# Recurrent scan on one core: the layer input gathered over two column tiles, its row sum taken by TensorE, and the stage behind the scan double buffered

### Which function is being tuned?

```python
def step(carry, tok):
    slots, St = carry
    q = tok @ sb_wq + sb_bq
    a = softmax(einsum('bd,bnd->bn', q, slots) / scale)
    read = einsum('bn,bnd->bd', a, slots)
    slot_out = read @ sb_wo + sb_bo
    wr = tok @ sb_ww + sb_bw
    g = sigmoid(a)[..., None]
    slots = (1 - g) * slots + g * (a[..., None] * wr[:, None, :])
    xh = tok @ p_win + p_bin
    ba = softmax((xh @ b_wq + b_bq) @ b_keys.T / scale)
    bindings = einsum('bn,bnd->bd', ba, slots)
    xh = xh + bindings @ bp_w + bp_b          # layer one's input
    for l in range(2):
        qkv = xh @ dn_wqkv[l] + dn_bqkv[l]
        # q, k, v of 4 heads of 16; k normalized; beta = sigmoid(...)
        Sk = einsum('bhij,bhj->bhi', St[l], kh)
        St[l] += (beta[..., None] * (vh - Sk))[..., None] * kh[:, :, None, :]
        o = einsum('bhij,bhj->bhi', St[l], qh)
        xh = layer_norm(xh + o @ dn_wo[l] + dn_bo[l])
    g2 = sigmoid(ba)[..., None]
    slots = (1 - g2) * slots + g2 * (ba[..., None] * xh[:, None, :] @ sup_w + sup_b)
    return (slots, St), slot_out + xh @ op_w + op_b
y = scan(step, ...)                           # 128 tokens
out = layer_norm(y) @ ow + ob
```

### Which lines change?

In the scan, the 16 matmuls over the base write alternately to the two 64-partition halves of a new `XT_` in another bank, and the weights that read it (`w_q0`, `from_x`) are stacked twice, so that their product adds the halves. The live rows are multiplied by `kap_b` (`kap` spread over the sequences) on TensorE, also alternating; `w3` and its sums on VectorE are gone. The biases that a row of ones in `xhT` carried are now added by VectorE (`b_q0`) and by four matmuls with `from_b`. The token's part of `XT_` no longer stands behind the wait for `u_ready`. `multipliers` is taken out of `query` and runs ahead of the wait for `E_`. In `scan_outputs` every buffer and bank between the engines is doubled, and each engine takes up the next group before it ends the one at hand.

```diff
-        XT_, XO_, U_ = bank[0][0:H, 0:B], bank[0][0:H, 32:32 + B], bank[0]
+        XT_, XO_, U_ = bank[6][:, 0:B], bank[0][0:H, 32:32 + B], bank[0]
...
+                step(pool.memset(turn_b[:, :], 0.0))
+                step(pool.memset(last_row[:, :], 0.0))
+                step(pool.memset(last_row[H:H + 1, :], 1.0))
+                step(pool.memset(first[:, :], 0.0))
+                step(pool.memset(first[0:1, :], 1.0))
...
+                    pe.matmul(bank[7][B * j:B * j + B, 64:64 + QB], last_row[:, :], w_qkv[:, 0, j, :], start=True, stop=True)
...
-                pe.matmul(bank[7][0:H + 1, 0:J * QB + 2 * H], turn_x[:, :], right[:, :], start=True, stop=True).then_inc(S["mixed_x"], 1)
+                pe.matmul(bank[7][:, 0:J * QB + 2 * H], turn_x[:, :], right[:, :], start=True, stop=True).then_inc(S["mixed_x"], 1)
+                pe.matmul(bank[4][:, 0:J * QB + 2 * H], turn_b[:, :], right[:, :], start=True, stop=True).then_inc(S["mixed_b"], 1)
+                pe.matmul(bank[5][:, 0:J * QB], twice[:, :], w_qkv[0:H, 0, :, :].rearrange("h j e -> h (j e)"), start=True, stop=True).then_inc(S["doubled"], 1)
...
-                def rows_of_xo(t, tau):
+                def rows_of_xo(c, t, tau):
                     j = tau % J
                     pe.wait_ge(S["xs_ready"], t + 1)
                     pe.matmul(XO_, xs[0:B, :], core.ident[0:B, 0:B], start=True, stop=True).then_inc(S["xoT_in_psum"], 1)
+                    if tau == 0:
+                        pe.wait_ge(S["base_p_ready"], c * 2 + 3)
+                    for h in range(2):
+                        pe.matmul(XT_[H * h:H * h + H, :], in_rep[tau % 4][:, Z.XH:Z.XH + H], eighth[:, :], start=True, stop=False)
+                    for b in range(J):
+                        pe.matmul(bank[2][B * b:B * b + B, 0:QB + 2 * H], first[:, :], from_b[:, b, :], start=True, stop=False)
                     pe.wait_ge(S["w2K_ready"], t + 1)
                     for h in range(2):
                         mm = pe.matmul(WK_[64 * h:64 * h + 64, :], w2K[0:B, :], alternate[:, h, :], start=True, stop=True)
...
-                        rows_of_xo(t, tau)
-                        pe.wait_ge(S["u_ready"], t + 1)
-                        pe.matmul(XT_, in_rep[tau % 4][:, Z.XH:Z.XH + H], quarter[:, :], start=True, stop=False)
-                        if tau == 0:
-                            pe.wait_ge(S["base_p_ready"], c * 2 + 3)
+                        rows_of_xo(c, t, tau)
                         pe.wait_ge(S["w2K_T_ready"], t + 1)
                         for p in range(B // 2):
-                            pe.matmul(XT_[:, 2 * p:2 * p + 2], base_p[:, p, :], w2K_T[:, 2 * p:2 * p + 2], start=False, stop=False)
-                        pe.wait_ge(S["w3_ready"], t + 1)
-                        pe.matmul(XT_, w3[:, :], same_b[:, 0:B], start=False, stop=True).then_inc(S["xhT_in_psum"], 1)
+                            half = slice(H * (p % 2), H * (p % 2) + H)
+                            pe.matmul(XT_[half, 2 * p:2 * p + 2], base_p[:, p, :], w2K_T[:, 2 * p:2 * p + 2], start=False, stop=False)
+                        pe.wait_ge(S["kap_ready"], t + 1)
+                        pe.wait_ge(S["row_p_ready"], t + 1)
+                        for i in range(live(tau)):
+                            half = slice(H * (i % 2), H * (i % 2) + H)
+                            row = row_p[:, i, :] if i else in_rep[tau % 4][:, Z.WRP:Z.WRP + H]
+                            mm = pe.matmul(XT_[half, :], row, kap_b[:, i, :], start=False, stop=i >= live(tau) - 2)
+                        mm.then_inc(S["xhT_in_psum"], 1)
                         pe.wait_ge(S["xhT_ready"], t + 1)
                         for j in range(J):
-                            mm = pe.matmul(bank[1][B * j:B * j + B, 0:QB], xhT[:, :], w_qkv[:, 0, j, :], start=True, stop=True)
+                            mm = pe.matmul(bank[1][B * j:B * j + B, 0:QB], xhT[:, :], w_q0[:, j, :], start=True, stop=True)
                         mm.then_inc(S["qkv_in_psum"], 1)
                         for j in range(J):
-                            pe.matmul(bank[2][B * j:B * j + B, 0:QB + 2 * H], xhT[:, :], from_x[:, j, :], start=True, stop=False)
+                            pe.matmul(bank[2][B * j:B * j + B, 0:QB + 2 * H], xhT[:, :], from_x[:, j, :], start=False, stop=False)
...
-                        act.copy(xhT[0:H, :], XT_).then_inc(S["xhT_ready"], 1)
+                        act.copy(xhT[:, :], XT_).then_inc(S["xhT_ready"], 1)
...
+                    def multipliers(tau):
+                        step(mul(prod_y[:, :, :], xh_rows[:, :, :], over_n(col(tau, Z.SQ), CH // J)))
+                        step(total(mult[:, 2::2], prod_y[:, :, :]))
+
                     def query(t, tau):
                         last = live(tau)
                         step.tick(mul(prod_e[:, KEEP, :], coefs[:, KEEP, :], l0[:, tau, :]))
-                        step(mul(prod_y[:, :, :], xh_rows[:, :, :], over_n(col(tau, Z.SQ), CH // J)))
-                        step(total(mult[:, 2::2], prod_y[:, :, :]))
                         dve.wait_ge(S["mult_ready"], t + 1)
                         mul(prod_e[:, 1:last, :], coefs[:, 1:last, :], mult[:, 1:last].unsqueeze(2).to_broadcast([P, last - 1, N])).then_inc(S["part_ready"], 1)
...
-                        step(dve.tensor_tensor_reduce(junk[:, :], gabn[:, :], col(tau, Z.BA), -0.25, 0.0, ALU.mult, ALU.add, cwr[:, :]))
-                        dve.wait_ge(S["row_p_ready"], t + 1)
-                        step(mul(prod_c[:, 1:last, :], row_p[:, 1:last, :], kap[:, 1:last].unsqueeze(2).to_broadcast([P, use, H])))
-                        step(total(part3[:, :], prod_c[:, 1:last, :].rearrange("p i d -> p d i")))
-                        stt(out=w3[:, :], in0=col(tau, Z.WRP), scalar=cwr[:, :], in1=part3[:, :], op0=ALU.mult, op1=ALU.add).then_inc(S["w3_ready"], 1)
+                        step(dve.tensor_tensor_reduce(junk[:, :], gabn[:, :], col(tau, Z.BA), -0.25, 0.0, ALU.mult, ALU.add, kap[:, 0:1]))
+                        mul(kap_b[:, 0:last, :], same_b[:, 0:B].unsqueeze(1).to_broadcast([P, last, B]), kap[:, 0:last].unsqueeze(2).to_broadcast([P, last, B])).then_inc(S["kap_ready"], 1)
...
+                        if tau < CH - 1:
+                            dve.wait_ge(loaded[(tau + 1) % 4], (c * 4 + (tau + 1) // 4) * 64 + 64)
+                            dve.wait_ge(S["row_p_ready"], t + 1)
+                            multipliers(tau + 1)
                         for l in range(Z.L):
                             if l == 0:
                                 dve.wait_ge(S["qkv_in_psum"], t + 1)
-                                dve.tensor_copy(qkv[:, :], E_).then_inc(S["qkv_ready"], 1)
+                                add(qkv[:, :], E_, b_q0[:, :]).then_inc(S["qkv_ready"], 1)
...
                                     step(ins)
-                                    dve.wait_ge(loaded[(tau + 1) % 4], (c * 4 + (tau + 1) // 4) * 64 + 64)
                                     query(t + 1, tau + 1)
...
+
+                def reads_of(g):
+                    n = g % 2
+                    pe.wait_ge(loaded[n], 64 * (g // 2 + 1))
+                    pe.wait_ge(S["kd_ready"], g + 1)
+                    if g > 1:
+                        pe.wait_ge(S["rT_ready"], g - 1)
+                    for b in range(GB):
+                        ps = R_[n][:, b * P:(b + 1) * P]
+                        pe.matmul(ps, wr[n][:, b, :], ka[n][:, b, :], start=True, stop=False)
+                        pe.matmul(ps, ur[n][:, b, :], kb[n][:, b, :], start=False, stop=False)
+                        mm = pe.matmul(ps, sup_b[:, :], kd[n][:, b, :], start=False, stop=True)
+                    mm.then_inc(S["rT_in_psum"], 1)
+
+                def outputs_of(g):
+                    n = g % 2
+                    pe.wait_ge(S["rT_ready"], g + 1)
+                    pe.wait_ge(S["xT_ready"], g + 1)
+                    if g > 1:
+                        pe.wait_ge(S["centred"], g - 1)
+                    for b in range(GB):
+                        pe.matmul(Y_[n][:, b * P:(b + 1) * P], rT[n][:, b, :], wo[:, :], start=True, stop=False)
+                        mm = pe.matmul(Y_[n][:, b * P:(b + 1) * P], xT[n][:, b, :], op_w[:, :], start=False, stop=True)
+                    mm.then_inc(S["y_in_psum"], 1)
+
+                def project(g):
+                    n = g % 2
+                    pe.wait_ge(S["y_ready"], g + 1)
+                    for b in range(GB):
+                        mm = pe.transpose(YT_[n][:, b * P:(b + 1) * P], y[n][:, b, :], core.ident[:, :])
+                    mm.then_inc(S["yT_in_psum"], 1)
+                    pe.wait_ge(S["yT_ready"], g + 1)
+                    if g > 1:
+                        pe.wait_ge(S["out_read"], g - 1)
+                    for b in range(GB):
+                        mm = pe.matmul(O_[n][:, b * P:(b + 1) * P], yT[n][:, b, :], ow[:, :], start=True, stop=True)
```

(162 more changed lines are left out.)

19 lines of the change are left out of this document (11 added, 8 removed).

### What does the profiler show before the change?

The page is one execution under the profiler, slowest core; times in us unless marked ns, Lnnn a source line. Parts: engine busy times, 40 slices in busy tenths (PEclk is TensorE's granted clock), DMA queues, the critical chain, the costliest instruction groups (busy, mean ns, idle before and its releaser), DMA issues. The chain is left out here.

```text
span 6188.4 us, 88847 instructions
## 1 busy us (share of the span) xinstructions
PE 3472.8 (56%) x24498; PEld 2586.1 (42%) x24499; DVE 3468.9 (56%) x12848; ACT 1421.9 (23%) x5876; POOL 538.3 (9%) x625
## 2 busy tenths in 40 slices
PE   6771009993335656555565655656555658415870
PEld 4541006772224444444444444444444436314650
DVE  3336314554537868687786877868687244450111
ACT  2211003331212222222222222222222144201220
POOL 0000660004610000000000000000000000012012
PEclk8885559996655555555555555555555577658995
DMA  5002122223210010101001010010101100003431
GB/s 172 21 0 78 46 72 78 77 77 103 93 45 14 17 26 14 29 14 27 16 16 28 16 27 16 15 28 14 29 14 27 55 3 0 1 18 100 133 111 31
DMA packets 357807, 263.33 MB, mean 43 GB/s; under 512 B 92452, under 2 KB 310741, under 8 KB 355349
## 3 DMA queue, kind: packets, MB, share of 16 engines
q1 hardware_dynamic: 341031, 225.31, 12.9%
q0 software_dynamic: 16384, 33.59, 1.8%
HBM read 161.64 MB, written 97.62 MB: 42 GB/s over the span
## 5 line engine op out<-in xcount | busy, mean ns | idle before, releaser
L1435 PE MATMUL banks<-scan_prod_e,scan_same_b 128*128 128x64 f32 x1728 | 402.1, 425 | 215.1 <-DVE scan_prod_e L1642 215.1
L1435 PEld LDWEIGHTS banks<-scan_prod_e,scan_same_b 128*128 128x128 f32 x1728 | 378.1, 330 | 290.5 <-DVE scan_prod_e L1642 290.5
L1499 PE MATMUL banks<-scan_w2K_T,scan_base_p 128*64 128x2 f32 x4096 | 454.8, 246 | 0.0
L1499 PEld LDWEIGHTS banks<-scan_w2K_T,scan_base_p 128*64 128x64 f32 x4096 | 452.4, 227 | 0.0
L1986 POOL MEMSET mha_head<- 128x8 f32 x1 | 0.1, 104 | 3249.4 <-POOLq L80 3249.4
L1490 PE MATMUL banks<-ident,scan_aK 32*64 32x16 f32 x512 | 50.7, 272 | 411.7 <-DVE scan_aK L1642 411.7
L1454 PE MATMUL banks<-ident,scan_no 32*16 32x32 f32 x2048 | 77.6, 230 | 307.3 <-DVE scan_no L1768 307.3
L1490 PEld LDWEIGHTS banks<-ident,scan_aK 32*64 32x64 f32 x512 | 37.2, 199 | 441.9 <-DVE scan_aK L1642 421.1
L2458 DVE COPY experts_y<-banks 128x256 f32<-128x256 f32 x64 | 27.2, 425 | 325.5 <-PE banks L2416 325.5
L842 PE MATMUL banks<-w_up,experts_xT 128*128 x576 | 208.8, 444 | 0.3 <-DVE experts_xT L881 0.3
L642 POOL DMA_INDIRECT dispatched<-dispatch_stage,dispatch_put x192 | 197.3, 1028 | 57.4 <-issue 57.4
(11 more groups left out here) (612 smaller groups left out, 9184.2 us busy)
## 6 DMA issues: line engine op xcount, KB each, us to landing
scan_in_rep<-record SPq DMA_DIRECT2D x524, 64.2 KB, 1.9
experts_w<-in_L_ffn_w_dram SPq DMA_DIRECT2D x128, 256.0 KB, 2.9
experts_x<-dispatched SPq DMA_DIRECT2D x288, 64.0 KB, 1.8
results<-experts_y SPq DMA_DIRECT2D x288, 64.0 KB, 1.6
dispatched<-attn_zeros SPq DMA_DIRECT2D x1, 16384.0 KB, 60.0
record<-scan_in_rec SPq DMA_DIRECT2D x8, 1028.0 KB, 4.1
dispatched<-attn_zeros SPq DMA_DIRECT2D x1, 8192.0 KB, 88.1
scan_keep_all<-keep SPq DMA_DIRECT2D x8, 1024.0 KB, 5.1
```

The source lines that it names most:

```text
L1435: mm = pe.matmul(A_, same_b[:, :], prod_e[:, i, :], start=i == 0, stop=i == last - 1)
L1499: pe.matmul(XT_[:, 2 * p:2 * p + 2], base_p[:, p, :], w2K_T[:, 2 * p:2 * p + 2], start=False, stop=False)
```

### How fast was the old version?

| what | value |
|---|---|
| median of three runs | 6190.57 us (6185.23 to 6361.78) |
| profiled execution, its own time | 6190.1 us |
| its span | 6188.4 us |
| VectorE busy | 3468.9 us, 56% |
| TensorE busy | 3472.8 us, 56% |
| ScalarE busy | 1421.9 us, 23% |
| 2700 to 3060 us, in the scan: VectorE, TensorE busy | 277.24, 211.32 of 360 us |
| granted TensorE clock there | 0.51 of full speed |
| `scan_qkv` of layer one (L1748), first and last start | 1838.1 and 4761.4 us |
| `after_scan_y` (L1910), first and last start | 4816.2 and 4978.9 us |

### Did it help?

The edit saved 4.3% of the run time.

| | before | after |
|---|---|---|
| median | 6187.9 us (4 runs) | 5919.56 us (4 runs) |
| ratio, 95% interval | | 0.957 (0.9548 to 0.9591) |
| profiled execution, its span | 6188.4 us | 5918.8 us |
| scan, first to last take-over of `E_` by VectorE | 1838.1 to 4761.4: 2923.3 us | 1839.2 to 4537.6: 2698.4 us |
| output stage, first to last `after_scan_y` from the banks | 4816.2 to 4978.9: 162.7 us | 4593.6 to 4709.0: 115.4 us |

The scan gave 224.9 us and the output stage 47.3 us, together 272.2 of the 269.6 us by which the span shrank; the other stages took 2.6 us more.

The account below looks back on a forecast made before the run. The prediction took the scan as a chain of waits over 128 serial steps, TensorE near 1.2 GHz, and the stage behind it as one serial chain. Sum: 6190 - 280 (scan) - 50 (output stage) + 3 (setup), about 5865 us, range 5800 to 5960.

Parts of the forecast that it names:

- The gather would halve: Scan, layer one's input: with 32 passes over two column tiles, the gather should issue in about 1.8 us rather than 3.5.
- The gather would start 1.0 us earlier: Scan, layer one's input: no longer waiting for the copy to u_stage saves 1.0 us, less 0.2 for the added biases.
- 280 us had been forecast for the scan: Whole scan: the mean gain is some 2.2 us a step, 280 us in 128 steps.
- VectorE would trade its product, sum and `w3`: Eight-row step: VectorE trades 1.95 us for kap_b's 0.45, TensorE pays about 0.7 more; VectorE gains about 1.6 us.
- In a step with four rows TensorE would go on setting the end: Scan step with four live rows: TensorE keeps setting the end; of 2.87 us of idle, about 2.4 gained.
- The multipliers would fill the wait: Late scan step: 0.9 us of multipliers fill VectorE's wait; taking them out of the rest gives 0.2 to 0.5 us more.
- VectorE would idle only where TensorE makes layer one's input: Scan: in the chain of waits, VectorE idles only where TensorE makes layer one's input; no separate size given.
- The output stage would be bound by TensorE at 17.5 us a group: Stage behind the scan: pipelining takes a group from 24.5 us to about 17.5, 50 us less in seven groups.
- Setup would add 3 us: Setup: the change adds 3 us to the kernel.

### Why the prediction came out right in direction and range, and 55 us too low

The forecast was 5865 us, 5800 to 5960; the kernel took 5919.56 us, 0.957 of before. **The main cause of the gain is that the gather of layer one's input runs in two column tiles of TensorE**: 32 passes (two for each 32-bit matmul, with weights of 64 columns) take 1.88 us instead of 3.55 in each of 128 steps, and in 112 of these VectorE still waits for what TensorE makes of the gather. With those matmuls put back into one tile, and all else as changed, the kernel took 6132.82 us and the scan was 214.2 us longer, of the 224.9 us that it had gained. The tiles pay that much only together with the sum of the live rows moved from VectorE to TensorE: with that sum put back alone the scan keeps 58.5 us of its gain.

- **The gather would halve, since shorter bursts already showed tiles overlapping.** Right: four passes over two tiles had taken as long as two in one, 0.42 and 0.40 us, and a burst of 32 scales the same way, 3.55 / 1.88 = 1.89. The two bursts that were compared differ in their rows too (32 and 128), but two passes over 32 rows in one tile (L1441) also take 0.40 us. The Trainium skill, "TensorE: Matmul & The Clock Gate", section "Why this matters for your kernels", says that matmuls with fewer than 128 output partitions run concurrently when each lands in its own column group, and states 2.38 times for three tiles of 32 columns that move 512; this trace agrees that they overlap, with 1.89 times for two tiles of 64 that move 2.
- **The gather would start 1.0 us earlier without the wait for `u_stage`, less 0.2 us for the added biases.** The first half is right, the price of the biases failed. Four bias matmuls, eight passes of 177 columns (0.82 us), stand ahead of the matmul on `w2K`, whose result the gather needs, and that matmul started 0.99 us after the start of `w2K` instead of 0.28. So they cost 0.71 us and not 0.2, and the gather starts 1.92 us behind `w2K` where it had started 2.20 behind: 0.28 us earlier and not 0.8. With the biases alone moved behind layer one's projection, and the token's part left in place, the matmul started at 0.28 us again, the gather at 1.21, the scan took 62.1 us less and the kernel 5856.21 us. That is the missing part: 280 us had been forecast for the scan, 224.9 came, and 287 came with the biases out of the way. What the wait for `u_stage` was worth is read from these rows; no run put it back alone.
- **VectorE would trade its product, sum and `w3` (1.95 us with eight rows) for 0.45 us, and TensorE pay 0.7 us.** Right in its sizes: `kap_b` took 0.42 us, and the row sum 1.04 us against the 0.40 of the single matmul. But by the biases the sum was ready 1.32 us earlier and not 1.9, counted from the start of `w2K`, and VectorE took over layer one's projection 1.30 us earlier and not 1.6. With the row sum put back on VectorE and the tiles kept, VectorE never waits for that projection any more, the scan is 166.4 us longer and the kernel took 6092.07 us. That is no clean price of the row sum: VectorE then waits 99.1 us for copies that the biases delay, against 21.9 us before the change. So tiles and row sum need each other: they shorten two engines' work between the same two points, and the later of the two ends sets the step. That is also why the losses of the three kernels with one part put back (214.2, 166.4 and 57.7 us) sum to more than the gain.
- **In a step with four rows TensorE would go on setting the end, 2.4 us gained.** TensorE does (1.30 us of idle time on VectorE), but 1.5 to 1.8 us were gained (20.75 to 19.27 and 18.95), for the bias matmuls again: with them moved, those steps took 18.25 to 18.56 us, 2.2 to 2.5 less than before. With eight rows 21.23 us became 19.39, 1.84 against the 1.8 to 2.1 forecast, in part by luck: 1.30 us came ahead of layer one where 1.6 were forecast, and 0.54 from the rest of the step where it was 0.2 to 0.5. There VectorE had only 0.26 us left to wait, so the biases could cost no more than about that; with them moved the step took 19.16 us.
- **The multipliers would fill the wait and unblock the early logits' matmuls, 0.2 to 0.5 us a late step.** Right in kind, too low in size: with them put back alone the scan was 57.7 us longer, next to nothing in the first three steps of a chunk and 0.5 to 1.0 us in late ones, where the burst of early matmuls (3.67 us with eight rows) holds back layer two's output. Not all of VectorE's freed 0.9 us a step is won: its wait ahead of layer two's `qkv` grew from 20.0 to 93.0 us over the scan.
- **VectorE would idle only where TensorE makes layer one's input.** Wrong, though the sum didn't rest on it: before the change that wait was 202 us of the 645 us that VectorE stood idle in the scan; the rest lies in other waits, 46.5 us of it for layer two's output.
- **The output stage would be bound by TensorE at 17.5 us a group, 50 us less.** Right: 24.52 became 17.63 us at the same granted clock of 0.50, and the stage took 47.3 us less. Its matmuls took as long as before (105.0 and 105.5 us busy), so what went are the waits between the four stages; no run put that part back alone.
- **Setup would add 3 us.** The scan began 1.1 us later.

### What carries over to other kernels?

When a chain of small matmuls is on the path, count its passes and look whether they write to one column tile; alternating tiles halved a burst of 32 here, though each moves only two columns, since the consumer adds the halves in the 0.39 us that it took before, its weights stacked twice. The stacking wasn't quite free: it takes all 128 rows, the row of ones that carried the biases had no place left, and the matmuls that replaced it cost 0.71 us a step where they stood. Then look at the other engine between the same two points, since it may be the next to end last. And put no matmul that can wait ahead of one that another engine is about to release: here 0.82 us of passes cost 0.71 us in every step where VectorE had that long to wait, and nothing that shows behind the urgent ones.

### What did the runs show of the hardware?

- A burst of 32 passes over two column tiles issues one every 0.055 us on average (1.88 us of passes, 1.79 us of weight loads), in one tile every 0.11 (3.55 and 3.53 us), both at the 1.2 GHz level (granted 0.51 in the scan); so the weight loads overlap across column tiles as well, though all use the same 128 rows.
- Eight passes of 177 columns over four column tiles of 32 take 0.82 us, and the next matmul, which `w2K` would have released earlier, starts 0.75 us behind their start (3037.60 to 3038.35).
- The output stage ran with a granted clock of 0.53 in the profile after the change and 0.60 in the one with the biases moved, where it took 106.4 us and not 115.4, with the same instructions in that stage; the windows of both profiles:

```profile
4594.00:4709.00 115.00, 105.47 (x353) 78.73 (x352) 47.67 (x82) 19.70 (x39) 0.00 (x0) 0.53 0.14 46
```

```profile
4532.00:4638.00 106.00, 96.47 (x353) 72.48 (x353) 47.76 (x83) 19.73 (x39) 0.00 (x0) 0.60 0.15 50
```

  The columns are TensorE's matmuls, its weight loads, VectorE, ScalarE and GpSimd, then clock, DMA share and GB/s. The figures lie between the two levels of 1.2 and 2.4 GHz (0.5 and 1 of full speed): TensorE was at the higher one for a larger part of the second. From one take-over of `y` to the next, a group took 17.63 us at a granted clock of 0.50 and 13.1 us at 0.76; one of the seven stretches was of the faster kind after the change, three with the biases moved, and two of the seven before the change, at 0.67, took 20.1 us and not 24.5. Of the 77.9 us by which the span with the biases moved was shorter, 9 us come from this and not from the scan; why the stage kept the higher level longer is open.
